# A transformer layer with 32 experts: the whole shared expert moved behind the expert blocks, sixteen norm buffers, and fewer weights cast and rows gathered

**Trace summary.** How to read it: one execution, slowest core, us unless ns; L and a number is a source line. 1 busy time by engine, 2 the same in 40 slices (tenths; PEclk the granted TensorE clock), 3 DMA queues, 4 the chain that set the end, 5 groups by cost and what they waited for, 6 DMA issues and landing times.

```text
span 2170.5 us, 33014 instructions; the slowest of 8 cores (2124.8 to 2170.5 us)
## 1 busy us (share of the span) xinstructions
PE 1741.7 (80%) x9469; PEld 831.2 (38%) x9469; DVE 954.9 (44%) x1676; ACT 955.1 (44%) x1093; POOL 562.2 (26%) x589
## 2 busy tenths in 40 slices
PE   3568788888878788968869899998999999984552
PEld 2323333333333333433425444444455545531221
DVE  5664636364554633445832222222233322214777
ACT  4557778787777879533302222222222222220000
POOL 6000000000000000000034454443444445415542
PEclk9789999999999999989989999999999999998776
DMA  8999999999999999999969999989988887569997
GB/s 228 200 114 110 108 114 110 112 111 109 111 110 111 109 110 209 162 188 144 236 192 263 272 275 253 296 239 269 275 283 281 277 272 193 135 228 316 329 324 275
DMA packets 112304, 436.79 MB, mean 201 GB/s; under 512 B 39824, under 2 KB 40208, under 8 KB 100560
## 3 DMA queue, kind: packets, MB, share of 16 engines
q0 software_dynamic: 74960, 296.42, 74.9%
q1 hardware_dynamic: 36032, 134.07, 17.2%
q10 hardware_dynamic: 1152, 4.19, 0.5%
HBM read 749.43 MB, written 196.61 MB: 436 GB/s over the span
## 4 chain that ended last, share of the span: by engine, by line
PE 45%; DMA 17%; DVE 13%; ACT 9%; issue 9%; DVEq 2%; another core or an unknown queue 2%; POOL 2%; ACTq 1%; SPq 0%; POOLq 0%
PE pbB L713 8%; PE pbB L719 8%; DMA wbytes<-wgbf,idxw 7%; PE pbS L695 7%; ACT pT L823 7%; PE pbS L478 7%; PE pbB L493 6%; DMA xnrows<-xn 3%; DMA cb<-ys,posu 3%; PE pbt L446 3%; DVE cb L1322 2%; PE pbt L676 2%; DMA xs<-xp 2%; DVE kmx L981 1%
## 5 line engine op out<-in xcount | busy, mean ns | idle before, releaser
L823 ACT ACTIVATE pT<-pbS 128x1024 bf16<-128x1024 f32 x544 | 534.4, 1022 | 85.5 <-PE pbS L478 79.0
L493 PE MATMUL pbB<-pT,V 128*128 128x512 bf16 (+3 forms) x1280 | 339.8, 357 | 29.3 <-DVE pT L1037 19.2
L905 ACT ACTIVATE ysb<-pbS 128x1024 f32<-128x1024 f32 x127 | 130.1, 1024 | 468.3 <-PE pbS L695 325.8
L713 PE MATMUL pbB<-wbytes,xT 128*128 x1016 | 254.8, 396 | 56.9 <-DMA wbytes<-wgbf,idxw 35.3
L1300 DVE TENSOR_TENSOR hmb<-pbB,hss 128x512 bf16<-128x512 f32 x127 | 87.9, 692 | 465.3 <-PE pbB L719 342.7
L719 PE MATMUL pbB<-wbytes,xT 128*128 x1016 | 244.5, 384 | 0.0
L695 PE MATMUL pbS<-wbytes,hTb 128*128 x1016 | 240.0, 379 | 0.9 <-ACT ysb L905 0.9
L1417 POOL DMA_INDIRECT wbytes<-wdbf,idxw x126 | 124.4, 988 | 347.2 <-PE pbS L695 327.9
L1368 POOL DMA_DIRECT2D wgbf<-wallg x26 | 13.0, 501 | 708.0 <-DMA wdbf<-walld 665.0
L493 PEld LDWEIGHTS pbB<-pT,V 128*128 128x128 bf16 x1280 | 119.6, 100 | 147.7 <-issue 63.9
L713 PEld LDWEIGHTS pbB<-wbytes,xT 128*128 128x128 bf16 x1016 | 99.8, 100 | 160.2 <-issue 79.5
(11 more groups left out here) (213 smaller groups left out, 2204.6 us busy)
## 6 DMA issues: line engine op xcount, KB each, us to landing
ys<-ysb SPq DMA_DIRECT2D x127, 512.0 KB
wgbf<-wallg POOLq DMA_DIRECT2D x26, 2048.0 KB, 47.3
wdbf<-walld POOLq DMA_DIRECT2D x26, 1024.0 KB, 56.5
xs<-xp SPq DMA_DIRECT2D x32, 512.0 KB, 7.8
wgbf<-wallg POOLq DMA_DIRECT2D x24, 512.0 KB
xst<-xp SPq DMA_DIRECT2D x16, 512.0 KB, 30.8
cb<-yout SPq DMA_DIRECT2D x16, 512.0 KB
yout<-cb SPq DMA_DIRECT2D x16, 512.0 KB
```

Source lines behind the costliest of these rows:

```text
L493: ins = TEN.matmul(pY[:, h * 512 + q0:h * 512 + q0 + w], V_P[hp % 2][:, kt * 192 + h * 64:kt * 192 + h * 64 + 128], pT[:, (s % 4) * 1024 + ...
L713: ins = TEN.matmul(pbB[:, 0:512], xT[:, xt0 + cc * 128:xt0 + (cc + 1) * 128], w_cols(i, 2 * cc * 1024), start=(cc == 0), stop=(cc == 7))
L823: SCA.activation(out=pT[:, (s % 4) * 1024:(s % 4 + 1) * 1024], in_=pS[:, (s % 2) * 1024:(s % 2 + 1) * 1024], func=AF.Exp).then_inc(e_done, 1)
L905: SCA.activation(out=ysb[:, (i % 2) * 1024:(i % 2 + 1) * 1024], in_=pbS[:, (i % 2) * 1024:(i % 2 + 1) * 1024], func=AF.Copy).then_inc(b_y, 1)
```

**Starting point.**

| | before |
|---|---|
| median of 3 runs | 2179.79 us (2171.22 to 2306.42) |
| profiled execution | 2171.73 us |
| its span, slowest core | 2170.5 us (cores: 2124.8 to 2170.5) |
| mean granted clock, that core | 0.925 |
| TensorE, VectorE, ScalarE, GpSimd busy | 80%, 44%, 44%, 26% |
| expert cast, gate and up, 2048 KB: issue to landing | 47.3 us |
| shared gate or up weights, 2048 KB, cast into SBUF: issue to landing | 76.3 us |
| chain of work that ended last, by engine | PE 45%, DMA 17%, DVE 13%, ACT 9%, issue 9% |

**Computes.**

```python
def attention(x, w_kv_down, w_kv_up, w_q, w_out):      # 16 heads of 64
    kv = (x @ w_kv_down) @ w_kv_up
    ...
    att = softmax(where(causal, q @ k.T * 64 ** -0.5, -inf))
    return (att @ v) @ w_out

def ffn(x, ...):                                       # H 1024, E 32, I 512, TOP_K 6, shared 1024
    shared_out = (silu(x @ shared_gate_w.T) * (x @ shared_up_w.T)) @ shared_down_w.T
    routing_weights = softmax(x @ router_weight.T)
    top_idx = top_k(routing_weights + e_score_bias, 6)
    ...
    out = sum over the 6 experts e of weight_e * ((silu(x @ gate_e) * (x @ up_e)) @ down_e)
    return out + shared_out

# L0_attn_x: (4, 4096, 1024) float32
x = x + attention(layernorm(x), ...)
x = x + ffn(layernorm(x), ...)
```

**Patch.** The whole shared expert (2048 tokens) runs in the tail, and none of it ahead of the blocks. Its float32 weights are laid out by the host in eight pieces of a gate and an up column group and one down matrix; they are cast into SBUF while the last twelve blocks run, without a copy in DRAM. For that the blocks from 115 on use only slots 3 to 6, each with weights of its own where it has an expert. Each tile's shared output is added to its row buffer ahead of the combine, and the tail goes through the tiles in order, with two PSUM banks for the down products. The norms write sixteen buffers, so that none waits for a store. Expert 0 is not cast to DRAM: block 0 loads its float32 weights with a casting DMA, and blocks 4, 8 and 12 gather them so where they belong to expert 0. Casts of expert 29 move in among the blocks, one slice of a sixth of an expert every fourth block. Row indices of padding are out of bounds, so that these rows are not gathered; the buffers are zeroed first.

```diff
 NBLK = 127
 NSLOT = 7
 A0 = 16512
-SEQ_TB = (2, 3, 0, 1)
-NFRONT = 2
-NPRE = 30
-ORDER = (8, 9, 10, 11, 0, 1, 2, 3, 12, 13, 14, 15, 4, 5, 6, 7)
-
+NPRE = 29
+JOWN = 115
+NGU = (3, 3, 2, 0)
+
+
+def _slot(j):
+    return j % NSLOT if j < JOWN else 3 + (j - JOWN) % 4
+
+
+def _loads(j):
+
+    return sum(1 + (b in (4, 8, 12)) for b in range(j + 1) if _slot(b) == _slot(j))
 
...
-    d_wg = nc.dram_tensor("wgbf", [4096, 8192], BF16, kind="Internal").ap()
-    d_wd = nc.dram_tensor("wdbf", [4096, 4096], BF16, kind="Internal").ap()
-    d_ws = nc.dram_tensor("wshbf", [128, 24576], BF16, kind="Internal").ap()
-    d_xt = nc.dram_tensor("xtail", [128, 8192], BF16, kind="Internal").ap()
+    d_wg = nc.dram_tensor("wgbf", [3968, 8192], BF16, kind="Internal").ap()
+    d_wd = nc.dram_tensor("wdbf", [3968, 4096], BF16, kind="Internal").ap()
...
-    xn4 = at("xn4", 196608, 4096, BF16)
-    wgu = at("wgu", 98304, 16384, BF16)
+    xn16 = at("xn16", 98304, 16384, BF16)
     xn2T = at("xn2T", 131072, 16384, BF16)
-    wdn = at("wdn", 163840, 8192, BF16)
-    smid_f = at("smid_f", 188416, 4096, BF16)
     tA = at("tA", 65536, 512, F32)
...
-    wgu_l = at("wgu_l", 24576, 16384, BF16)
-    x_l = at("x_l", 57344, 8192, BF16)
-    wdn_l = at("wdn_l", 73728, 8192, BF16)
-    smid_l = at("smid_l", 90112, 4096, BF16)
+    wgu_l = at("wgu_l", 0, 16384, BF16)
+    wdn_l = at("wdn_l", 32768, 8192, BF16)
+    x_l = at("x_l", 49152, 16384, BF16)
+    smid_l = at("smid_l", 81920, 8192, BF16)
...
             SYN.wait_ge(ln_xn, t + 1)
             SYN.dma_start(out=d_xn[t * 128:(t + 1) * 128, :],
-                          in_=xn4[:, (t % 4) * 1024:(t % 4 + 1) * 1024]).then_inc(xn_out[t % 4], 16)
-        SYN.wait_ge(ln_xT, 8)
-        SYN.dma_start(out=d_xt.rearrange("p (cc k) -> p cc k", cc=8),
-                      in_=xn2T[:].rearrange("p (cc k) -> p cc k", cc=8)[:, :, 0:1024]).then_inc(xt_out, 16)
-        for j in range(2):
-            SYN.wait_ge(wsh_in[j], 16)
-            SYN.dma_start(out=d_ws[:, j * 8192:(j + 1) * 8192],
-                          in_=wgu[:, j * 8192:(j + 1) * 8192]).then_inc(ws_out, 16)
-        SYN.wait_ge(wsh_in[2], 16)
-        SYN.dma_start(out=d_ws[:, 16384:24576], in_=wdn[:]).then_inc(ws_out, 16)
-        for i in range(8):
-            SYN.wait_ge(s_add, 2 * i + 2)
-            x1_store(tile_of[i])
+                          in_=xn16[:, t * 1024:(t + 1) * 1024]).then_inc(xn_out[t % 4], 16)
+        SYN.wait_ge(ln_xT, 16)
+        for tb in range(4):
+            SYN.dma_start(out=d_xt[:, tb * 4096:(tb + 1) * 4096].rearrange("p (cc k) -> p cc k", cc=8),
+                          in_=xn2T[:].rearrange("p (cc k) -> p cc k", cc=8)[:, :, tb * 512:(tb + 1) * 512]
+                          ).then_inc(xt_out, 16)
 
         for i in range(NBLK):
             SYN.wait_ge(b_y, i + 1)
             SYN.dma_start(out=d_ys[i * 128:(i + 1) * 128, :],
                           in_=ysb[:, (i % 2) * 1024:(i % 2 + 1) * 1024]).then_inc(y_out[i % 2], 16)
-            if i == NBLK - 4:
-                SYN.wait_ge(b_down, NBLK - 3)
-                SYN.wait_ge(ws_out, 48)
-                SYN.dma_start(out=wgu_l[:, 0:8192], in_=d_ws[:, 0:8192]).then_inc(l_in[0], 16)
-            if i == NBLK - 3:
-                SYN.wait_ge(b_down, NBLK - 2)
-                SYN.wait_ge(xt_out, 16)
-                SYN.dma_start(out=x_l[:], in_=d_xt[:, :]).then_inc(l_in[1], 16)
-                SYN.dma_start(out=wgu_l[:, 8192:16384], in_=d_ws[:, 8192:16384]).then_inc(l_in[2], 16)
-            if i == NBLK - 2:
-                SYN.wait_ge(b_down, NBLK - 1)
-                SYN.dma_start(out=wdn_l[:], in_=d_ws[:, 16384:24576]).then_inc(l_in[3], 16)
+            if i == JOWN:
+                SYN.wait_ge(b_down, JOWN)
+                SYN.wait_ge(xt_out, 64)
+                for tb in range(3):
+                    SYN.dma_start(out=x_l[:, tb * 4096:(tb + 1) * 4096],
+                                  in_=d_xt[:, tb * 4096:(tb + 1) * 4096]).then_inc(l_x[tb], 16)
+            if i == JOWN + 8:
+                SYN.wait_ge(b_down, JOWN + 9)
+                SYN.dma_start(out=x_l[:, 12288:16384], in_=d_xt[:, 12288:16384]).then_inc(l_x[3], 16)
 
         def c_store(u):
...
         def shared_gu(j):
-            tb, hc = SEQ_TB[j // 8], j % 8
+            tb, hc = j // 8, j % 8
             g0 = (j % 2) * 512
-            front = j < 8 * NFRONT
-            wsb = wgu if front else wgu_l
-
-            def tokens(cc):
-                return (xn2T[:, cc * 2048 + tb * 512:cc * 2048 + (tb + 1) * 512] if front else
-                        x_l[:, cc * 1024 + tb * 512:cc * 1024 + (tb + 1) * 512])
-
             if j == 0:
-                TEN.wait_ge(wsh_in[0], 16)
-                TEN.wait_ge(o_add, 16)
-                TEN.wait_ge(ln_xT, 12)
-            if j == 8 * NFRONT:
                 TEN.wait_ge(b_y, NBLK)
-                TEN.wait_ge(l_in[0], 16)
-                TEN.wait_ge(l_in[1], 16)
+            if hc == 0:
+                TEN.wait_ge(l_x[tb], 16)
+            if tb == 0:
+                TEN.wait_ge(l_gu[hc], 16)
             if j >= 2:
                 TEN.wait_ge(s_silu, j - 1)
             for cc in range(8):
                 ins = TEN.matmul(pbS[:, g0:g0 + 512],
-                                 wsb[:, cc * 1024 + hc * 128:cc * 1024 + (hc + 1) * 128], tokens(cc),
+                                 wgu_l[:, hc * 2048 + cc * 128:hc * 2048 + (cc + 1) * 128],
+                                 x_l[:, tb * 4096 + cc * 512:tb * 4096 + (cc + 1) * 512],
                                  start=(cc == 0), stop=(cc == 7))
             ins.then_inc(s_gate, 1)
-            if j == 0:
-                TEN.wait_ge(wsh_in[1], 16)
-            if j == 8 * NFRONT:
-                TEN.wait_ge(l_in[2], 16)
             if j >= 2:
                 TEN.wait_ge(s_mul, j - 1)
             for cc in range(8):
                 ins = TEN.matmul(pbS[:, 1024 + g0:1536 + g0],
-                                 wsb[:, 8192 + cc * 1024 + hc * 128:8192 + cc * 1024 + (hc + 1) * 128], tokens(cc),
+                                 wgu_l[:, hc * 2048 + 1024 + cc * 128:hc * 2048 + 1024 + (cc + 1) * 128],
+                                 x_l[:, tb * 4096 + cc * 512:tb * 4096 + (cc + 1) * 512],
                                  start=(cc == 0), stop=(cc == 7))
             ins.then_inc(s_up, 1)
 
         def shared_down(t):
             q, tt = t // 4, t % 4
-            smid, wsd = (smid_f, wdn) if q < NFRONT else (smid_l, wdn_l)
-            if t == 4 * NFRONT:
-                TEN.wait_ge(l_in[3], 16)
+            bank = pbB if t % 2 == 0 else pJ
+            sm0 = (q % 2) * 4096
+            if t == 0:
+                TEN.wait_ge(l_dn, 16)
             for n in range(2):
-                if 2 * t + n >= 2:
-                    TEN.wait_ge(s_add, 2 * t + n - 1)
+                if t >= 2:
+                    TEN.wait_ge(s_add, 2 * (t - 2) + n + 1)
                 for hc in range(8):
                     if tt == 0 and n == 0:
                         TEN.wait_ge(s_mul, 8 * q + hc + 1)
-                    ins = TEN.matmul(pbB[:, n * 512:(n + 1) * 512],
-                                     smid[:, hc * 512 + tt * 128:hc * 512 + (tt + 1) * 128],
-                                     wsd[:, hc * 1024 + n * 512:hc * 1024 + (n + 1) * 512],
+                    ins = TEN.matmul(bank[:, n * 512:(n + 1) * 512],
+                                     smid_l[:, sm0 + hc * 512 + tt * 128:sm0 + hc * 512 + (tt + 1) * 128],
+                                     wdn_l[:, hc * 1024 + n * 512:hc * 1024 + (n + 1) * 512],
...
-        norm_tp(10)
-        router(9)
-        norm_tp(11)
-        router(10)
-        for j in range(5):
-            shared_gu(j)
-            if j < 4:
-                norm_tp(12 + j)
-            router(11 + j)
-        shared_gu(5)
-        shared_gu(6)
-        shared_gu(7)
+        for t in range(10, 16):
+            norm_tp(t)
+            router(t - 1)
+        router(15)
         ranks()
-        TEN.wait_ge(wsh_in[2], 16)
-        TEN.wait_ge(r_shift, 1)
-        for tt in range(4):
-            shared_down(tt)
         block_experts()
-        for hc in range(8):
-            shared_gu(8 + hc)
-            if hc >= 1:
-                row_list(2 * hc - 2)
-                row_list(2 * hc - 1)
-        row_list(14)
-        row_list(15)
-        for tt in range(4):
-            shared_down(4 + tt)
-
+        for t in range(16):
+            row_list(t)
 
...
-        for tb in range(NFRONT, 4):
-            for hc in range(8):
-                shared_gu(tb * 8 + hc)
-            for tt in range(4):
-                shared_down(tb * 4 + tt)
+        for j in range(8):
+            shared_gu(j)
+        j = 8
+        for t in range(16):
+            shared_down(t)
+            for _ in range(NGU[t % 4] if t < 12 else 0):
+                shared_gu(j)
+                j += 1
 
...
         def row_norm(t):
             if t == 0:
```

(221 more changed lines are left out.)

64 lines of the change are left out of this document (10 added, 54 removed).

**Outcome.** The kernel now needs 1.5% less time.

| | before | after |
|---|---|---|
| median of 11 runs | 2176.61 us (2168.69 to 2306.42) | 2153.19 us (2133.56 to 2301.52) |
| profiled execution, slowest core | 2170.5 us | 2138.3 us |
| mean span of the eight cores | 2150.7 us | 2117.6 us |

The ratio after to before is 0.9854, 95% interval 0.9812 to 0.9895: 1.5% faster, about 32 us, where 2055 us was forecast. The ratio leaves out the executions in which one die's cores ran longer than the other's at a lower clock (the medians of the table hold them), and of the kernel that gathers padding again only the four cores of the undisturbed die are compared, with the same four of the changed kernel.

A forecast was written before the change was run, and what follows sets the result against it. The prediction took DMA, 0.98 busy, to starve TensorE in the blocks and to bound the tail. 2171 less 122 up to the blocks' end and 3 in the tail is 2046; with some loss 2055 us, range 2005 to 2110.

The forecast's parts named there:

- Start of block 0: End of attention to block 0: without norm-buffer store waits logits near 955 us, then 80 us of routing; start near 1035, not 1101.
- The blocks: Blocks 0 to 126: 754 us of undisturbed TensorE, the rest DMA starvation; with DMA work removed, 770 us instead of 827.
- some back: In the blocks: more stored tokens, expert 0 in float32 and expert 29's cast offset part of the removed DMA work; unsized.
- The tail: After the blocks: DMA stage, 67 MB in about 210 us, shared expert's 166 us nearly hidden; 243 us taken as 240.
- the way to a slower kernel: Tail: TensorE's clock stays at 0.74, tail grows 80 us, DMA gives back only 40 ahead; 2210 us, slower by over 2% 0.04.
- The sum: Whole kernel: 2171 - 122 - 3 is 2046 us; with some loss, 2055 us.
- a reserve: Whole kernel: "some loss" allowed on top of the summed 2046 us, giving 2055 us.

**Why the prediction was wrong.**

**The main cause of the measured outcome.** The kernel is 1.5% faster because block 0 starts 49 us earlier, at 1054.6 instead of 1103.3 us by the mean of the eight cores, while the stages behind it take 16 us longer, 14 of them in the blocks. With four norm buffers put back alone, block 0 started 27 us later and the kernel took 2176.01 us, nearly as long as before the change (ratio 0.9958): the buffers are the larger part of the gain. Of the other 22 us, 15 lie between the logits and block 0 (86.8 us instead of 102.2). Most of them need expert 29's cast gone from the DMA engines ahead of the blocks: with that cast alone put back, block 0 started 17.7 us later and the stretch took 98.6 us, as TensorE waited 25 to 30 us for the gathered rows of block 0 instead of 5 to 6. The shared expert's additions and products, which stood between the steps of the routing before, are gone too. What they are worth was not tried alone, nor what the removed cast of expert 0 is worth.

**Start of block 0: right mechanism, mis-sized.** The prediction held that the waits for the norm buffers' stores go and that routing becomes shorter, and put block 0 at 1035 us instead of 1101, 66 us earlier. The slowest core showed 1056.3. The logits came at 969.6 us instead of the forecast 955, and the stretch from there took 86.8 us instead of 80, among it a fill of 3.5 us that the change had added: with that and the work on the indices of padding gone it took 82.2. That this start also needs less work on the DMA engines, 17.7 us for one expert's cast, the prediction did not have.

**The blocks: the step that failed.** The prediction said that the 827 us of the blocks held 73 us of DMA starvation, that "the earlier start pays only as far as DMA work goes too. It does", and took 57 us off for work removed ahead of the blocks: the cast of expert 0, the shared weights' cast, store and reload. It treated the DMA busy at 0.98 as one backlog that runs from attention into the blocks. On the slowest core before the change the DMA engines were 1.00 busy in the 50 us up to 1100, but only 0.52 in the 50 us from there on, where block 0 starts; after the change they were 0.54 and 0.50 busy from 1000 to 1100 us. Work removed ahead of the blocks let block 0 start earlier, as far as VectorE's tables allowed, and beyond that bought idle DMA engines; it took nothing off the blocks. It also counted the cast of the shared weights (57 us) as gone, though the change moves it into the last twelve blocks. What the blocks wait for is work issued inside the stage, and the change raised it. With all cast slices moved out of the blocks they took 773.7 us instead of 825.3 and hardly waited for weights (2.5 us against 32.9). With the six slices of expert 29 alone moved out they took 810.5 us. The prediction had listed this cast as taking "some back"; it took back 15 us in the blocks for 18 won ahead of them. Against it stands one part that the sum had left out: with padding gathered again the blocks took 35 us more on the same four cores, 16 of them ahead of block 115 and 19 behind it, where this gather meets the cast of the shared weights. Compared with the kernel before, the blocks up to block 115 took 7 us more: expert 29's slices and waits of about 9 us for expert 0's float32 weights, less what padding saves. From block 115 to the last eviction they took 8 us more (81.2 instead of 73.4), where the shared weights land; that this cast is the cause was not tried alone.

The Trainium skill ("DMA: Bandwidth & Descriptors", Issuing engines are not separate DMA queues) says that DMAs issued by any engine run on the same 16 engines and interleave. The traces agree: SyncE's store of an output block took 11.5 us while GpSimd's float32 weights landed (0.99 and 0.87 busy around it), and with padding's rows gathered again the waits for gathered weights grew from 35 to 56 us by the mean of cores 0 to 3.

**The tail: forecast 240 us for 243, mis-sized.** By the prediction's own count, on the slowest core from the DMA wait behind block 125's products on, it took 256 us. From the last eviction on it took 237.7 us instead of 236.4 by the mean of the cores, and on the slowest core 244.7 instead of 236.3. The 83 us of shared expert that moved there hid for the most part, and the clock did not stay at 0.74 as the way to a slower kernel had it; it rose to 0.94 to 0.97. But it isn't free: with seven eighths of the gate and up products left out the tail was 15 us shorter. Against this stand row gathers that start earlier, by the mean of the cores 10 us behind the last block's products instead of 21. In the program no reload of weights is issued ahead of the last store any more; that this is the reason was not tried.

**The sum.** Forecast gains were 66 us at the start, 57 in the blocks and 3 in the tail, less a reserve; measured were 49, -14 and -1 by the mean of the cores. On the slowest core, in the prediction's own count, the stages were forecast as 1035, 770 and 240 us and took 1056, 826 and 256: of the 93 us missed the blocks are 56.

**What to carry to other kernels.**

A DMA busy share near one in two neighbouring stages is not one backlog: look at the share in the 50 us where the second stage starts, and if it drops there, work removed ahead of it can let the second stage start earlier, but takes nothing off its length. Work moved into a stage whose DMA engines are 0.77 to 0.84 busy was not free here: each small piece cost 2.9 us. When two changes in one stage cancel, or two are needed for one gain, only putting each back alone shows them.

**What the runs showed that was not expected.**

- Gathering 3968 padding rows, 8.1 MB or 28 us at 285 GB/s, cost 35 us in the blocks of the changed kernel, 19 of them in blocks 115 to 126.
- The changed kernel's tail differs by die: 230.2 us on cores 0 to 3 and 245.2 on cores 4 to 7, the first combine 35.5 and 47.7 us behind the last block. Before the change both were near (234.7 and 238.1). In the runs with four norm buffers, with halved slices, with no cast among the blocks and with the thinned shared expert, all on one chip, cores 0 to 3 were the later ones; in the two runs with expert 29's cast in front and with padding, on another chip, cores 4 to 7 were. In the changed kernel ScalarE sat idle for 12.6 to 18.3 us and VectorE for 12.7 to 18.4 us on each of cores 4 to 7, ending 29 to 37 us behind the last block's products, with nothing in the core's own trace that ended it; on cores 0 to 3 neither did. The cause wasn't tried.
- A fill of 128x4096 bfloat16 with zeros on VectorE took 3.47 us, right ahead of block 0.
